# A vision transformer layer in one kernel: new orders in the experts, and the spikes and their products by token halves

### What is the reference?

```python
h = tokens(x)                                  # patches, convolution, layer norm, dense: 16 x 36 tokens of 128
h = concat([cls_tok, h], axis=1)               # 16 x 37 = 592 tokens

# attention on spikes: spike(v) = floor(clip(v, 0, 4) + 0.5)
xs = spike(layernorm(h))
qkv = xs @ Wqkv.T
qkv = (qkv - mean(qkv)) * rsqrt(var(qkv) + 1e-5) * gamma + beta     # mean and variance over all 592 tokens
q, k, v = spike(q), spike(k), spike(v)                              # 8 heads of 16
out = spike(spike(q @ k.T) @ v * 0.25)
h = h + out @ Wproj.T + bproj

# experts: 8 of them, the best 2 of each token weigh in, all are computed for all tokens
xf = layernorm(h)
gates = softmax(top2(xf @ router_w))
for e in range(8):
    y = layernorm(xf + relu(xf @ w1[e] + b1[e]) @ w2[e] + b2[e]) * gamma[e] + beta[e]
    out = out + gate[e] * y
h = h + out
```

### Which lines change?

Spikes: VectorE makes all three steps of one half of the tokens and then those of the other; TensorE multiplies keys and queries of the first half, then of the second, then the values. The second remainder of the weights goes from GpSimd to VectorE, two `first_row_off` go from VectorE to GpSimd, and `low_first(0)` goes behind the attention scores. Experts: `first(0, 2)` gets banks 6 and 7, the gates are made ahead of `low(1, 0)` and GpSimd waits for them, `turn_back(e - 1)` goes from ahead of `first(e + 1, 2)` to behind `second(e, 2)`, `low(e + 1, 0)` goes ahead of `weigh(e - 2)`, and ScalarE's order follows. The last expert is turned back once, into banks 2 and 3, and the beta terms are added earlier.

```diff
+        def first_bank(e, f):
+
+            return 6 if (e, f) == (0, 2) else 2 * (f % 2)
...
             def remainder(part):
 
                 pool.wait_ge(wpart_ok, part + 1)
-                left = wrem[:, part - 1, :, :] if part else wtT[:, :, :]
-                nc.gpsimd.tensor_tensor(wrem[:, part, :, :], left, wpart[:, part, :, :], ALU.subtract).then_inc(wrem_ok, 1)
+                nc.gpsimd.tensor_tensor(wrem[:, part, :, :], wtT[:, :, :], wpart[:, part, :, :], ALU.subtract).then_inc(wrem_ok, 1)
 
...
 
             remainder(0)
-            pool.wait_ge(diag_ok, 6)
-            remainder(1)
-            pool.wait_ge(sc_ps, 1)
+            first_row_off(0)
+            pool.wait_ge(qkv_ps, 1)
+            first_row_off(1)
+            pool.wait_ge(spike_ok, 7)
             first_row_off(2)
             first_row_off(3)
             pool.wait_ge(av_ps, 1)
...
             pool.wait_ge(gap, 1)
             nc.gpsimd.tensor_tensor(gs[:, 3, :], cst[:, C_E:C_E + 1].to_broadcast([128, TILES]), gs[:, 2, :],
                                     ALU.pow).then_inc(gexp, 1)
+            pool.wait_ge(gate_ok, 1)
             pool.wait_ge(w2_low, 2)
             centre_second(2)
             first_row_off(4)
             pool.wait_ge(acc_ok, 2)
             for k in range(E):
+                if k > 1:
+                    add(k - 2)
                 if k + 2 < E:
                     low_second(k + 2)
-                if k > 1:
-                    add(k - 2)
                 if k + 3 < E:
                     centre_second(k + 3)
                 if k + 5 < E:
                     first_row_off(k + 5)
                 if k + 4 < E:
                     low_first(k + 4)
+            pool.wait_ge(beta_sb, 1)
             add(E - 2)
 
 
...
             stay_awake(6, 7)
 
...
-            for which, bank in ((1, 0), (0, 2), (2, 6)):
-                for n in range(2):
-                    pe.wait_ge(xs_ok, n + 1)
-                    for part in range(3):
-                        mm = nc.tensor.matmul(PS[:, bank + n, 0:TOK // 2], wpart[:, part, which, :], xs[:, HALVES[n]],
-                                              start=(part == 0), stop=(part == 2))
-                    mm.then_inc(qkv_ps, 1)
+            for n, which, bank in ((0, 1, 0), (0, 0, 2), (1, 1, 0), (1, 0, 2), (0, 2, 6), (1, 2, 6)):
+                pe.wait_ge(xs_ok, n + 1)
+                for part in range(3):
+                    mm = nc.tensor.matmul(PS[:, bank + n, 0:TOK // 2], wpart[:, part, which, :], xs[:, HALVES[n]],
+                                          start=(part == 0), stop=(part == 2))
...
             def first(e, f, begin=False):
                 q = e * FT + f
-                if q >= 2:
+                if q > 4:
                     pe.wait_ge(lo_ok, q - 1)
+                elif q == 3:
+                    pe.wait_ge(lo_ok, 2)
+                elif q == 2:
+                    pe.wait_ge(acc_ok, 2)
...
-                        mm = nc.tensor.matmul(PS[:, 2 * (f % 2) + n, 0:TOK // 2], w[i], X3p[:, j, HALVES[n]],
+                        mm = nc.tensor.matmul(PS[:, first_bank(e, f) + n, 0:TOK // 2], w[i], X3p[:, j, HALVES[n]],
...
-            pe.wait_ge(acc_ok, 2)
...
                 second(e, 0)
                 for f in range(1, FT):
-                    if f == 2:
-                        if e + 1 == E:
-                            pe.wait_ge(s_gb, 32)
-                            pe.wait_ge(wT_sb, 1)
-                            for t in range(TILES):
-                                mm = nc.tensor.matmul(tile5(0, t), wT[:, 128 * t:128 * t + 128], fb[:, :], start=True, stop=True)
-                            mm.then_inc(beta_ps, 1)
-                        if e:
-                            turn_back(e - 1)
                     if e + 1 < E and f < 3:
                         first(e + 1, f)
+                    if e + 1 == E and f == 2:
+                        pe.wait_ge(s_gb, 32)
+                        pe.wait_ge(wT_sb, 1)
+                        for t in range(TILES):
+                            mm = nc.tensor.matmul(tile5(0, t), wT[:, 128 * t:128 * t + 128], fb[:, :], start=True, stop=True)
+                        mm.then_inc(beta_ps, 1)
                     second(e, f)
+                    if e and f == 2:
+                        turn_back(e - 1)
             pe.wait_ge(lo_ok, E * FT)
             turn_back(E - 1, 2)
-            turn_back(E - 1, 6)
...
             nc.scalar.activation(Hc[:, :, 1:NT], h1b, ACT.Identity, bias=c0[:, 1:2]).then_inc(h_ok, 1)
+            bf16_part(1)
             root(2)
-            bf16_part(1)
             last_diagonals(2)
             act.wait_ge(h0_ok, 3)
             nc.scalar.activation(H[:, :, 1:NT], ysb[:, :].rearrange("p (b n) -> p b n", b=B), ACT.Identity,
                                  bias=c0[:, 0:1]).then_inc(h_ok, 1)
+            high_first(0)
             bf16_part(2)
-            high_first(0)
-            high_first(1)
...
             bn_roots(0, 2, 1)
+            high_first(1)
...
+            for half in range(2):
+                act.wait_ge(x3_part, half + 1)
+                nc.scalar.activation(X3p[0:1, 1, HALVES[half]], X3[0:1, HALVES[half]], ACT.Copy, scale=0.0).then_inc(x3_low, 1)
             act.wait_ge(h2t_ps, 1)
             nc.scalar.copy(acc[:, 0:4, :], PS[:, 6, :].rearrange("p (t d) -> p t d", d=D)).then_inc(acc_ok, 1)
             nc.scalar.copy(acc[0:TOK - 512, 4, :], PS[0:TOK - 512, 7, 0:D]).then_inc(acc_ok, 1)
-            means(6)
...
             def roots(e):
                 act.wait_ge(ssq_ok, e * TILES + TILES)
+                if e:
+                    act.wait_ge(ffac, e)
...
-            def squares(e, tiles):
-                act.wait_ge(turn_ps, e + 1)
-                if e:
-                    act.wait_ge(ffac, e)
-                sums(e, tiles)
-
             for e in range(E):
                 if e > 1:
                     sums(e - 2, range(2, TILES))
...
                     roots(e - 2)
                 if e + 1 < E:
                     high(e + 1, 0)
+                    if 0 < e < E - 2:
+                        high_second(e + 2)
+                    high(e + 1, 1)
+                    if e == 0:
+                        high_second(2)
+                    elif e < 4:
+                        high_first(e + 4)
+                    high(e + 1, 2)
+                    if e == 0:
+                        high_first(4)
+                        means(6)
+                        means(7)
                 else:
                     act.wait_ge(wT_ps, 1)
                     nc.scalar.copy(wT[:, :], wide(0, PAD)[0:E, :]).then_inc(wT_sb, 1)
-                if e + 2 < E:
-                    high_second(e + 2)
-                if e + 1 < E:
-                    high(e + 1, 1)
-                if e < 4:
-                    high_first(e + 4)
-                if e == 0:
-                    means(7)
-                else:
-                    squares(e - 1, range(2))
-                if e + 1 < E:
-                    high(e + 1, 2)
+                if e:
+                    act.wait_ge(turn_ps, e)
+                    if e > 1:
+                        act.wait_ge(froot, 2 * e - 2)
+                    sums(e - 1, range(2))
             sums(E - 2, range(2, TILES))
             roots(E - 2)
             act.wait_ge(turn_ps, E)
-            act.wait_ge(ffac, E - 1)
+            act.wait_ge(froot, 2 * E - 2)
             sums(E - 1, range(TILES), 2)
...
-            first_row_off(0)
-            first_row_off(1)
+            dve.wait_ge(wpart_ok, 2)
+            nc.vector.tensor_tensor(wrem[:, 1, :, :], wrem[:, 0, :, :], wpart[:, 1, :, :], ALU.subtract).then_inc(wrem_ok, 1)
 
             flat_c = Hc[:, :, :].rearrange("p b n -> p (b n)")
             flat_h = H[:, :, :].rearrange("p b n -> p (b n)")
             dve.wait_ge(bc_ps, 2)
             dve.wait_ge(h_ok, 3)
             for half in range(2):
-                own.mark(nc.vector.scalar_tensor_tensor(spk[:, HALVES[half]], flat_c[:, HALVES[half]], 0.0,
+                own.then(nc.vector.scalar_tensor_tensor(spk[:, HALVES[half]], flat_c[:, HALVES[half]], 0.0,
                                                         wide(4, TOK)[:, HALVES[half]], ALU.max, ALU.mult))
-            for half in range(2):
-                dve.wait_ge(dve_own, own.n - 1)
-                own.mark(nc.vector.tensor_scalar(spk2[:, HALVES[half]], spk[:, HALVES[half]], TIE, CAP, ALU.add, ALU.min))
-            for half in range(2):
-                dve.wait_ge(dve_own, own.n - 1 + half)
+                own.then(nc.vector.tensor_scalar(spk2[:, HALVES[half]], spk[:, HALVES[half]], TIE, CAP, ALU.add, ALU.min))
                 nc.vector.tensor_scalar(xs[:, HALVES[half]], spk2[:, HALVES[half]], RNE, RNE, ALU.add,
                                         ALU.subtract).then_inc(xs_ok, 1)
-            low_first(0)
-
             def stats(which, c, n, bank):
 
-                dve.wait_ge(qkv_ps, 2 * n + c + 1)
```

(64 more changed lines are left out.)

4 lines of the change are left out of this document (removed).

### Where does the old version spend its time?

How to read it: one execution, slowest core, us unless ns; L and a number is a source line. 1 busy time by engine, 2 the same in 40 slices (tenths; PEclk the granted TensorE clock), 3 DMA queues, 4 the chain that set the end, 5 groups by cost and what they waited for, 6 DMA issues and landing times.

```text
span 155.7 us, 2906 instructions
## 1 busy us (share of the span) xinstructions
PE 130.2 (84%) x1016; PEld 115.9 (74%) x1016; DVE 105.8 (68%) x294; ACT 81.1 (52%) x264; POOL 58.9 (38%) x60
## 2 busy tenths in 40 slices
PE   5999989998797589998696599898989989899210
PEld 5998665788697469887596599788989889788200
DVE  4147894277889988578749726939494949583764
ACT  1360470687567565269457058665665655464500
POOL 8933522031400614000099157494927060403120
PEclk9999999999999955799999779999999999999965
DMA  5999927999910063000000000000000000000002
GB/s 145 250 284 237 242 74 179 305 315 267 313 42 0 4 161 115 2 0 0 0 6 0 1 0 0 5 4 1 0 1 0 4 0 0 0 4 0 2 0 78
DMA packets 10684, 11.84 MB, mean 76 GB/s; under 512 B 1239, under 2 KB 8286, under 8 KB 10478
## 3 DMA queue, kind: packets, MB, share of 16 engines
q1 hardware_dynamic: 9922, 11.18, 26.2%
q10 hardware_dynamic: 396, 0.36, 1.0%
q0 software_dynamic: 352, 0.12, 0.4%
HBM read 11.32 MB, written 0.30 MB: 75 GB/s over the span
## 4 chain that ended last, share of the span: by engine, by line
DVE 29%; PE 26%; issue 22%; ACT 8%; DMA 6%; POOL 6%; POOLq 1%; SPq 1%; DVEq 0%; ACTq 0%
PE PS L527 6%; DMA wsh<-in_L_tok_conv_w_dram 6%; DVE sq L1310 5%; PE PS L678 5%; PE PS L695 5%; DVE hs L1249 4%; DVE ysum L1285 4%; ACT hs L913 3%; PE PS L704 3%; PE PS L475 2%; POOL parts L435 2%; ACT spare L785 2%; POOL wrem L407 2%; DVE pre L1148 1%; PE PS L545 1%
## 5 line engine op out<-in xcount | busy, mean ns | idle before, releaser
L678 PE MATMUL PS<-X3p,parts 128*128 128x296 f32 x192 | 33.9, 314 | 5.1 <-DVE hs L1249 4.9
L1249 DVE SCALAR_TENSOR_TENSOR hs<-PS,hs 128x592 fp32r<-128x592 f32 x32 | 24.2, 771 | 18.5 <-ACT hs L913 18.5
L913 ACT ACTIVATE hs<-PS 128x592 fp32r<-128x592 f32 x32 | 21.2, 664 | 25.4 <-PE PS L695 22.7
L678 PEld LDWEIGHTS PS<-X3p,parts 128*128 128x128 f32 x192 | 28.1, 194 | 7.9 <-DVE hs L1249 7.0
L695 PE MATMUL PS<-hs,parts 128*128 128x296 f32 x192 | 31.0, 305 | 0.0
L695 PEld LDWEIGHTS PS<-hs,parts 128*128 128x128 f32 x192 | 28.2, 193 | 0.2
L475 PE MATMUL PS<-cst 128*128 128x128 f32 x176 | 24.8, 299 | 0.6 <-DVE A L1191 0.6
L475 PEld LDWEIGHTS PS<-cst 128*128 128x128 f32 x176 | 23.0, 210 | 1.2 <-DVE A L1191 0.8
L426 POOL TENSOR_TENSOR acc<-acc,sq 128x640 f32<-128x640 f32 x7 | 10.9, 1561 | 17.4 <-DVE sq L1310 17.4
L421 POOL TENSOR_TENSOR parts<-cen,parts 128x512 fp32r<-128x512 f32 x6 | 7.7, 1280 | 18.1 <-ACT parts L796 18.1
L918 ACT ACTIVATE junk<-PS 128x128 bf16<-128x128 f32 x40 | 10.5, 278 | 6.7 <-PE PS L704 4.9
(11 more groups left out here) (183 smaller groups left out, 206.2 us busy)
## 6 DMA issues: line engine op xcount, KB each, us to landing
raw<-in_L_ffn_w_dram SPq DMA_DIRECT2D x8, 512.0 KB, 8.5
head<-in_L_ffn_w_dram SPq DMA_DIRECT2D x4, 512.0 KB, 7.3
xin<-in_x_dram SPq DMA_DIRECT2D x2, 864.0 KB, 9.2
wsh<-in_L_tok_conv_w_dram SPq DMA_DIRECT2D x6, 192.0 KB, 10.2
wsh<-in_L_tok_conv_w_dram SPq DMA_DIRECT2D x4, 168.0 KB, 10.1
gbc<-in_L_ffn_gamma_dram SPq DMA_DIRECT2D x1, 512.0 KB
out_dram<-acc SPq DMA_DIRECT2D x2, 128.0 KB, 1.8
wt<-in_L_attn_Wqkv_dram SPq DMA_DIRECT2D x1, 192.0 KB, 11.5
```

The source lines that it names most:

```text
L678: mm = nc.tensor.matmul(PS[:, 2 * (f % 2) + n, 0:TOK // 2], w[i], X3p[:, j, HALVES[n]], start=(i + j == 0), stop=(j == 1))
L913: nc.scalar.activation(in_halves(hs[:, 0, f, :]), halves(2 * (f % 2)), ACT.Relu).then_inc(hi_ok, 1)
L1249: nc.vector.scalar_tensor_tensor(in_halves(hs[:, 1, f, :]), halves(2 * (f % 2)), 0.0, in_halves(hs[:, 0, f, :]).bitcast(F32), ALU.max, ALU ...
```

### How fast was the old version?

| what | value |
|---|---|
| time, two runs | 155.76 and 157.4 us, median 156.58 us |
| the profiled execution's own time, and its span | 157.62 us, span 155.7 us |
| busy: TensorE, VectorE, ScalarE, GpSimd | 130.2, 105.8, 81.1, 58.9 us |
| one `high` (L913), one `low` (L1249) | 664 ns, 771 ns |
| one `close_sum` half (L1285), one tile of `weigh` (L1310) | 518 ns, 344 ns |
| one `add` on GpSimd (L426) | 1561 ns |
| TensorE's waits at `turn_back` (L704) from 90 us on, for `weigh` | 4.5 us in 6 waits |
| starts of `turn_back` in the chain | 92.33, 100.21, 108.65, 116.86, 125.06 and 133.25 us |
| granted TensorE clock, 54 to 66 us; 74 to 88 us; 88 to 97 us | 0.58; 1.00; 0.81 |

### Did it help?

New time over old: 0.922, so faster.

The changed kernel takes 144.9 us (median of 11 runs, 144.36 to 147.02), the kernel before 157.23 us (median of 10). The ratio is 0.922, with a 95% interval of 0.9188 to 0.9252: 7.8% faster. The profiled executions have spans of 155.7 and 143.3 us, 12.4 us apart.

A forecast was written before the change was run, and what follows sets the result against it. The prediction took the chain of waits to run through what the change moves in four places; 1.2 + 3.3 + 4.2 + 2.3 = 11.0 us gave 145.6 us, and with some given back by tight handoffs 146.3 us, range 143.5 to 150.

The forecast's parts named there:

- steady experts: Experts' loop: with the turning behind `second(e, 2)`, one expert takes 7.5 instead of 8.2 us; 4.2 us over six.
- Products of the spikes: Start of the products: weight remainder under 1 us on VectorE, TensorE starts about 1.2 us earlier, statistics end 1.2 us earlier.
- Gates: Gates ahead of `low(1, 0)`, GpSimd held back: 3.3 us, of 2.9 for TensorE's wait and 1.7 for the clock.
- Tail: Last weighing off PSUM: with its own banks and the beta sum done before, it follows `weigh(6)` at once; 2.3 us.
- The strongest way to not faster: Every expert: GpSimd's `add` and VectorE's `low(e + 1, 0)` make weights or banks late, stalls lower the clock; 157 us.

### Why was the prediction right in sum, and in which steps not?

The prediction was 146.3 us, range 143.5 to 150, and faster by over 2% with a chance of 0.94; measured were 144.9 us against 157.23 us. The sum held because two errors of opposite sign met: a stage that gave 3.9 us had no term, and the steady experts gave 2.1 us less than their term. That they nearly cancel is luck.

The 12.4 us between the spans are waits between engines, and work at a lower clock behind some of them, taken away in five stages. The main cause lies in the one that gave most, 3.9 us: from the spikes of the attention's values to the norm of the experts. There, before, GpSimd's subtractions ran beside two VectorE operations of 592 columns and stretched them from 0.47 us each to 1.30 and 1.41 us; TensorE stood 1.03 us, and its granted clock was 0.50 (1.2 of 2.4 GHz) from 54 to 64 us. The changed kernel holds GpSimd back until these two operations are done. With GpSimd put back there alone, it took 147.98 us, 3.1 us more, with the long operations, the gap of 1.04 us and the low clock all back. Of the 3.4 us that the stage was then longer, 1.1 us are TensorE's later start behind the two operations and 2.3 us are its work behind that at the lower clock. The Trainium skill's SBUF — State Buffer, Who interferes with whom, says that VectorE and GpSimd share a pair of ports, that whoever issues first has it for its whole instruction, and that `tensor_scalar` in a two-port mode contends for it. By that rule the long operations are waits for GpSimd's, and the trace agrees, 2.71 us beside it and 0.94 us alone.

This stage is the step that failed by omission: the prediction read only the start of the products, the gates, the experts and the tail, and had no term for the moved GpSimd work or for the clock at 54 to 64 us, though the page before showed slices of 5, 5 and 7 there. The gap lowered the clock: with GpSimd beside the spikes and the gap filled by ten more idle matmuls, the clock stayed 1.00 and the work behind took 12.3 instead of 14.6 us, though the filling itself was 1.1 us too long and the stage took 16.2 instead of 17.4 us. It isn't the only way down: in the kernel before with GpSimd held back, the time was 154.59 us, and the clock fell there still in the profiled execution, behind waits of 0.9 and 0.4 us at the scores; by their mean clocks it did not in three of the eleven.

Products of the spikes, predicted 1.2 us by an earlier start of TensorE: measured 1.4 us to the values' spikes. The weight remainder that was to take under 1 us on VectorE took 0.82 us. TensorE started only 0.9 us earlier, not 1.2 us, counted from the spread of the norm; the rest came in the statistics behind it. No run tried this part alone.

Gates, predicted 3.3 us for the wait and most of the slow clock behind it: 3.1 us, so the size was right. Its make-up wasn't. The stage up to the closing of expert 0 is 3.1 us shorter, nearly all by the wait, and the 1.5 us that the clock had cost in expert 1 (8.86 us, against 7.35 us in a run of the old order in which it stayed full) were given back, since ScalarE makes eight means ahead of a relu there and TensorE waits 1.79 us for it. With the gates behind two `low` and GpSimd free again, the kernel took 147.91 us, 3.0 us more, and the stage was 2.9 us longer; one gate operation of 40 columns then takes 1.22 instead of 0.20 us. What else the change does to the start of the experts is worth 0.2 us without the gates' new place.

Steady experts, predicted 4.2 us by 7.5 instead of 8.2 us for each of six: this is the term that was mis-sized. Six of them gave 2.1 us. The wait that was to go was read as 0.73 us, which is the idle time of the weight loads; the matmuls waited 0.52 us for the weighing. Experts 2, 5 and 6 do take 7.4 us each, near the 7.3 us of the loads and the turning, but expert 3 takes 8.8 us, where one VectorE operation on 5 columns lasts 1.22 us and ends with GpSimd's, and the last gives back 0.5 us. The price of the place was not read right either: it was argued as a gain of the turning alone. With the turning at its old place in the changed kernel the time was 153.73 us, 8.8 us more, and with the new place alone in the kernel before it was 162.29 us, 4.6 us slower than that kernel beside it. An expert takes 8.25 us with all old orders, 9.17 us with the turning alone moved, 8.93 us with VectorE's and ScalarE's orders moved and the turning not, and 7.73 us with all three moved. With the turning alone moved, the product of tile 2 still starts 4.8 us behind the closing of an expert, as it waits for banks that VectorE frees only behind the weighing; with all moved it starts 4.0 us behind it in most experts.

Tail, predicted 2.3 us by own banks and an earlier sum of the beta terms: 2.5 us, and the trace has the mechanism predicted. The weighing off PSUM starts 2.2 us after the last turning has begun and follows the weighing of expert 6 at once, where it had followed GpSimd's sum and the beta terms. No run tried this part alone.

The strongest way to not faster, stalls in every expert that lower the clock again, did not come in this kernel. Half of it came in a neighbour: in the kernel before with the turning alone moved, the waits for banks were 12.3 instead of 4.9 us and the time 162.29 us, but the clock stayed at 1.00 from 96 to 146 us.

### What carries over to other kernels?

Where three engines pass one buffer around, an order may be worth nothing by itself; here the turning's new place alone lost 4.6 us. Move one engine's order and look which wait takes the old one's place, then move the others with it, and price the set. Look for every operation that takes several times its usual length beside another engine's work (40 columns in 1.22 us), and ask what stands behind it; holding the other engine back by one wait gave 3 us here, and with the gates' order 3 us again. Count what such a wait costs behind it as well: two thirds of the first 3 us were work at the lower clock. Read every stage in which the clock row dips, also those that the change seems only to touch.

### What did the runs show of the hardware?

The granted clock fell behind waits of about 1 us with work around them (1.04 us with GpSimd put back beside the values' spikes, clock 0.58 from 54 to 62 us), yet a wait of 1.79 us in the changed kernel left it at 1.00, and the same wait in the run with that gap filled was followed by 0.82 from 82 to 88 us. The length of a wait alone doesn't settle it. Nor does the kernel: two executions with the same instructions up to the experts and the same waits of 0.9, 0.4 and 1.0 us around the attention were at half the clock for about 10 us and about 7 us, and the stage took 17.95 and 16.71 us. Run by run, the kernel before took 157 to 158 us at mean clocks of 0.927 to 0.936 and 153.7 to 156.3 us at 0.948 to 0.969, so time and clock go together, over up to 4 us in one kernel; the changed kernel stayed at 0.966 to 0.980. What starts a fall in one execution and not in the next is not shown.

VectorE's `low`, which reads PSUM, did not lengthen beside GpSimd: it took 0.77 us throughout, while an addition of 5 columns between two SBUF operands took 1.22 us.
